# The down projection of an int8-weight feed-forward block: eight row tiles with stationary activations, or Strassen's seven products with stationary weights

## The chip, the cores and the metric

One Trainium2 chip, eight cores, one program on all of them. Each core computes 1024 token rows of the output by itself, with no traffic between cores. The metric is the device time of the slowest core in microseconds; for the kernel before it is 1541.48 us, the median of three runs (1540.86 to 1542.0).

## The reference

A transformer layer on x of shape 4 x 2048 x 2048, float32:

```
x = x + attention(layernorm(x))
h = layernorm(x)
gate = silu(h @ Wg.T),  up = h @ Wu.T          # Wg, Wu: 5632 x 2048
y = x + (gate * up) @ Wd.T                     # Wd: 2048 x 5632
W = (wq.astype(float32) - 128) * scale[:, None]   # wq int32 in 0..255, one scale for each output
```

The change touches the last line alone: of act = gate * up (1024 x 5632 for a core) and Wd, with the scales s_down and the residual x (x1 in the code).

## The kernel before, in words

Five programs run side by side, one for each of PE, DVE, ACT, POOL (GpSimd) and SP, and meet at semaphores. Attention and the output projection come first; from about 576 us on come the parts whose functions end in `_second`.

**Gate and up projection.** 44 iterations i (`NM`), even ones for gate and odd ones for up, each with Strassen's seven products M5, M3, M1, M2, M4, M6, M7 (`product`, line 1440) of eight matmuls. The four blocks of weights B22, B12, B11, B21 come by DMA from SP into a ring of four int32 buffers (`weights`, line 1337), ACT makes bf16 of them (`cast`, line 1721), DVE forms the five sums and differences (`blend`, line 1581), and results are put together on DVE (lines 1629 to 1659) and ACT (1739, 1771). In odd iterations DVE writes the product of gate and up (`gated`, line 1591) into `act`, which has hidden units on its partitions and the 1024 tokens along it. 44 such tiles stay in SBUF.

**Down projection before.** Four rounds ds of 512 output columns, with the eight PSUM banks as eight tiles of 128 tokens. The tokens are stationary: a matmul loads a 128x128 piece of `act` and moves 512 columns of weights past it. 44 matmuls of 512 columns go into each bank: 8 x 4 x 44 = 1408 in all (`tensor_second`, lines 1483 and 1513). Weights come in 88 pieces of 128x1024 int32 over the same four buffers; DVE casts each to bf16 (`cast`, line 1540) into a ring of 12, eight pieces ahead. A finished bank is multiplied by the scale (line 1678) and added to the residual (line 1681) on DVE. ACT issues the loads of the residual tiles (`residual`, line 1786) and the stores of results (line 1796). PE starts a bank of the next round as soon as DVE has read it.

**What sets the order.** Every queue is written out by hand: the order of calls in `tensor_second`, `vector_second`, `scalar_second`, `sync_second` and `gpsimd_second` is the order in which an engine works, and a wait holds all that stands behind it on the same engine. DMA transfers issued from SP go out in that order too.

Of the kernel before, what the change touches and what calls it, by code (L numbers as in the profile page):

```python
# [15 lines left out]
DM = 2048  # L16
# [130 lines left out]
def memory(nc):  # L147
# [116 lines left out]
    al.free(*["ps_m%d" % i for i in range(8)])  # L264
    m.ps_y = [None] * 8
    for i in (6, 7, 0, 1, 2, 3, 4, 5):
        m.ps_y[i] = ps("ps_y%d" % i, [128, 512])
# [142 lines left out]
def sync_program(e, d, m, s):  # L410
# [8 lines left out]
    for n in range(2, NT):  # L419
# [903 lines left out]

def sync_second(e, d, m, s):

    def weights(n):
# [21 lines left out]
    for n in range(STG, PIECES + 88):  # L1348
        weights(n)


def gpsimd_second(e, d, m, s):
# [5 lines left out]
    e.wait_ge(*s.x1_out[0].at(6))  # L1358
    e.wait_ge(*s.x1_out[1].at(7))
    e.wait_ge(*s.pe.at("m", NM - 1, M7))  # L1360
    e.dma_start(out=m.sdbc[:, :], in_=d.s_down_b).then_inc(*s.s_down_in.dma("s_down"))
# [6 lines left out]
def tensor_second(t, d, m, s):  # L1368
# [107 lines left out]
    for ds in range(4):  # L1476
        g0 = PIECES + ds * 22

        def part(s0, s1, tt):
            for sec in range(s0, s1):  # L1480
                for j in range(2):
                    hc = sec * 2 + j
                    i = t.matmul(m.ps_y[BANKS_Y[tt]][:, :], m.act[hc][:, tt * 128:(tt + 1) * 128],
                                 m.ring[(g0 - PIECES + sec) % RING][:, j * 512:(j + 1) * 512], start=(hc == 0), stop=(hc == NH - 1))
            return i

        for sec in range(4):
            t.wait_ge(*s.dve.at("cast", g0 + sec))
        for tt in range(8):
            if ds:  # L1490
                t.wait_ge(*s.dve.at("y", (ds - 1) * 8 + tt))
            elif tt == 0:
                t.wait_ge(*s.dve.at("c11", NM - 2))
            elif tt == 3:
                t.wait_ge(*s.act.at("c5", NM - 1))
            elif tt == 4:
                t.wait_ge(*s.act.at("c2", NM - 1))
            elif tt == 5:
                t.wait_ge(*s.dve.at("c21", NM - 1))
            elif tt == 6:  # L1500
                t.wait_ge(*s.dve.at("c22", NM - 1))
            elif tt == 7:
                t.wait_ge(*s.dve.at("c11", NM - 1))
            i = part(0, 4, tt)
        i.then_inc(*pe.up("used", g0))
        for sec in range(1, 4):
            pe.also("used", g0 + sec)
        for sec in range(4, 18):
            t.wait_ge(*s.dve.at("cast", g0 + sec))
            for j in range(2):  # L1510
                hc = sec * 2 + j
                for tt in range(8):
                    i = t.matmul(m.ps_y[BANKS_Y[tt]][:, :], m.act[hc][:, tt * 128:(tt + 1) * 128],  # L1513
                                 m.ring[(g0 - PIECES + sec) % RING][:, j * 512:(j + 1) * 512], start=False, stop=False)
            i.then_inc(*pe.up("used", g0 + sec))
# [169 lines left out]
def scalar_second(a, d, m, s):  # L1685
# [75 lines left out]
    for i in range(NM):  # L1761
# [124 lines left out]
```

## Time and profile of the kernel before

| | |
|---|---|
| median of three runs | 1541.48 us (1540.86 to 1542.0) |
| profiled execution, span of the slowest core | 1539.4 us (cores: 1535.7 to 1539.4) |
| PE busy | 1503.6 us, 98% of the span |
| DVE busy | 878.3 us, 57% |
| ACT busy | 641.7 us, 42% |
| POOL busy | 140.4 us, 9% |
| DMA | 215.14 MB, mean 140 GB/s |
| down projection on PE | 1231.1 to 1535.1 us |

The page is one execution, seen on its slowest core. Its own time is the span; the runs that are timed lie about 2 us above it. Busy shares are averages over stages with different limits, so the stage that the change touches has to be read by itself.

### The profile page before, as it was taken

The page shows a single profiled execution, that of the slowest core. Times are in us where ns is not written, and L with a number is a line of the kernel's source. Part 1 is how long each engine was busy: PE and PEld are TensorE (multiplying, and loading weights), DVE is VectorE, ACT ScalarE, POOL GpSimd, SP SyncE. Part 2 cuts the span into 40 slices and gives each one's busy share as a digit, 9 for nine tenths or more (in the row PEclk, how much of TensorE's full clock was granted, in tenths as well). Part 3 has the DMA queues.
Part 4 walks back from the last instruction along what each step waited for, and adds up shares of the span by engine and source line. Part 5 has one row for each costly group of instructions (what it writes and reads, how often), then busy time and mean ns, then how long its engine had stood idle before and what let it go on. Part 6 is the DMA issues. An engine that isn't in the chain of part 4 may idle for free.

```text
span 1539.4 us, 27871 instructions; the slowest of 8 cores (1535.7 to 1539.4 us)
## 1 busy us (share of the span) xinstructions
PE 1503.6 (98%) x8856; PEld 757.4 (49%) x8856; DVE 878.3 (57%) x1610; ACT 641.7 (42%) x1024; POOL 140.4 (9%) x323
## 2 busy tenths in 40 slices
PE   7899999999999999999999999999999999999998
PEld 5555544456666664444444444444444444444443
DVE  6855448555665534566676676766767634242412
ACT  4744326666666662226554555445554400000000
POOL 0000004124433440000000000000000000000000
PEclk9999999999999999999999999999999999999999
DMA  9961051002131226445655555565555597767651
GB/s 215 243 150 49 1 92 32 15 15 43 30 56 29 34 66 178 171 159 160 185 186 168 164 167 180 182 184 165 165 168 189 174 292 232 232 187 228 189 162 55
DMA packets 58252, 215.14 MB, mean 140 GB/s; under 512 B 7424, under 2 KB 7680, under 8 KB 53376
## 3 DMA queue, kind: packets, MB, share of 16 engines
q1 hardware_dynamic: 42848, 164.34, 34.0%
q0 software_dynamic: 5904, 32.25, 10.3%
q10 hardware_dynamic: 9360, 16.78, 3.9%
q8 instruction: 77, 1.26, 0.3%
q14 instruction: 63, 0.52, 0.1%
HBM read 219.34 MB, written 16.78 MB: 153 GB/s over the span
## 4 chain that ended last, share of the span: by engine, by line
PE 90%; DVE 3%; DMA 2%; issue 2%; ACT 2%; DVEq 0%; POOL 0%; ACTq 0%; SPq 0%; POOLq 0%
PE ps_m__59 L1440 4%; PE ps_m__58 L1440 4%; PE ps_m__55 L1440 4%; PE ps_m__56 L1440 4%; PE ps_m__60 L1440 4%; PE ps_m__57 L1440 4%; PE ps_m__54 L1440 4%; PE ps_m__61 L1440 4%; PE ps_cx__41 L812 3%; PE ps_f__45 L724 3%; PE ps_cq__30 L581 2%; PE ps_v__28 L617 2%; PE ps_y__64 L1513 2%; PE ps_y__66 L1513 2%; PE ps_y__62 L1513 2%
## 5 line engine op out<-in xcount | busy, mean ns | idle before, releaser
L1540 DVE TENSOR_SCALAR ring<-stg 128x1024 bf16<-128x1024 int32 x88 | 59.2, 692 | 158.8 <-PE ps_y__65 L1513 89.5
L500 POOL TENSOR_TENSOR p<-p,mask__2 128x64 bf16<-128x64 bf16 (+1 forms) x256 | 95.5, 377 | 151.6 <-ACT p L1297 148.2
L1730 ACT ACTIVATE gate<-c,sgate_c__8 128x512 bf16<-128x512 f32 x88 | 63.3, 719 | 87.7 <-DVE c L1646 59.7
L1581 DVE TENSOR_TENSOR wc<-b,wc 128x1024 bf16<-128x1024 bf16 x132 | 90.5, 685 | 10.3 <-ACT b L1721 7.7
L1721 ACT ACTIVATE wc<-stg 128x1024 bf16<-128x1024 int32 x88 | 92.1, 1047 | 0.0
L1721 ACT ACTIVATE b<-stg 128x1024 bf16<-128x1024 int32 x88 | 92.0, 1045 | 0.0
L812 PE MATMUL ps_cx__41<-v,p 128*128 128x129 bf16 x832 | 87.8, 220 | 0.6 <-POOL p L500 0.3
L812 PEld LDWEIGHTS ps_cx__41<-v,p 128*128 128x128 bf16 x832 | 61.2, 97 | 38.1 <-issue 9.6
L1440 PE MATMUL ps_m__57<-xc,wc 128*128 128x512 bf16 x320 | 75.6, 379 | 0.5 <-DVE c L1629 0.5
L1297 ACT ACTIVATE p<-ps_s__42 128x512 bf16<-128x512 f32 (+3 forms) x128 | 61.8, 482 | 32.9 <-PE ps_s__42 L783 23.2
L1591 DVE SCALAR_TENSOR_TENSOR act<-c,sup_c__9,gate 128x512 bf16<-128x512 f32 x88 | 66.1, 752 | 16.3 <-DVE c L1659 4.5
L1440 PE MATMUL ps_m__59<-xc,wc 128*128 128x512 bf16 (+2 forms) x320 | 73.9, 374 | 1.2 <-ACT b L1721 1.2
L1297 ACT ACTIVATE p<-ps_s__43 128x512 bf16<-128x512 f32 (+4 forms) x128 | 60.9, 476 | 33.6 <-PE ps_cx__46 L812 13.0
L1440 PE MATMUL ps_m__58<-xc,wc 128*128 128x512 bf16 (+2 forms) x320 | 73.9, 374 | 0.6 <-DVE c L1639 0.6
L1440 PE MATMUL ps_m__56<-xc,wc 128*128 128x512 bf16 x312 | 73.7, 379 | 0.0
L1440 PE MATMUL ps_m__60<-xc,wc 128*128 128x512 bf16 x304 | 71.8, 379 | 0.3 <-DVE wc L1581 0.3
L1440 PE MATMUL ps_m__55<-xc,wc 128*128 128x512 bf16 x304 | 71.8, 379 | 0.2 <-DVE c L1639 0.2
L1440 PE MATMUL ps_m__54<-xc,wc 128*128 128x512 bf16 x304 | 71.8, 379 | 0.0
L1031 DVE CAST kno<-ps_f__45 128x512 bf16<-128x512 f32 x56 | 38.4, 686 | 57.9 <-PE ps_cx__41 L812 37.1
L1440 PE MATMUL ps_m__61<-xc,wc 128*128 128x512 bf16 x296 | 69.9, 379 | 0.0
L1297 ACT ACTIVATE p<-ps_s__44 128x512 bf16<-128x512 f32 (+4 forms) x128 | 58.3, 455 | 21.1 <-PE ps_s__44 L783 11.3
L724 PE MATMUL ps_f__45<-kvT,wuk 128*128 128x512 bf16 x224 | 57.5, 378 | 0.0
(384 smaller groups left out, 2955.9 us busy)
## 6 DMA issues: line engine op xcount, KB each, us to landing
stg<-wg SPq DMA_DIRECT2D x88, 512.0 KB, 6.5
stg<-wu SPq DMA_DIRECT2D x88, 512.0 KB, 6.7
stg<-wd SPq DMA_DIRECT2D x88, 512.0 KB, 5.6
x<-x_oth SPq DMA_DIRECT2D x8, 1024.0 KB, 9.4
x<-x_own SPq DMA_DIRECT2D x8, 1024.0 KB, 12.3
wo_sb<-w_o POOLq DMA_DIRECT2D x16, 512.0 KB, 5.2
x1t<-x_own SPq DMA_DIRECT2D x8, 1024.0 KB, 5.8
x_scr<-x1t POOLq DMA_DIRECT2D x8, 1024.0 KB, 4.6
```

Source lines behind the costliest of these rows:

```text
L500: e.tensor_tensor(m.p[:, i % PRING, z0:a0 + 64], m.p[:, i % PRING, z0:a0 + 64], m.mask[:, 64 + z0 - a0:128], ALU.mult).then_inc(*pool.up(" ...
L724: i = t.matmul(out, m.wuk[g % 2][:, c, (h % 4) * 128:(h % 4 + 1) * 128], m.kvT[:, c, n * 512:(n + 1) * 512], start=(c == 0), stop=(c == 3))
L812: i_mm = t.matmul(m.ps_cx[b][:, j // 2, j % 2 * (VD + 1):(j % 2 + 1) * (VD + 1)], m.p[:, u % PRING, j * 128:(j + 1) * 128], m.v[:, h, kc, ...
L1031: v.tensor_copy(m.kno[h % KRING][:, n * 512:(n + 1) * 512], ps).then_inc(*dve.up("k", h, n))
L1297: a.activation(m.p[:, i % PRING, a0:512], m.ps_s[i % 3][:, a0:512], AF.Exp, scale=SCALE).then_inc(*act.up("exp", i))
L1440: j = t.matmul(product_bank(m, i, r)[:, cols], slot(m, i, r)[:, c * 128:(c + 1) * 128], m.xc[r][:, c, cols], start=(fresh and c == 0 and c ...
L1513: i = t.matmul(m.ps_y[BANKS_Y[tt]][:, :], m.act[hc][:, tt * 128:(tt + 1) * 128], m.ring[(g0 - PIECES + sec) % RING][:, j * 512:(j + 1) * 5 ...
L1540: v.tensor_scalar(m.ring[j % RING][:, :], m.stg[n % STG][:, :], -128.0, None, ALU.add).then_inc(*dve.up("cast", n))
L1581: v.tensor_tensor(slot(m, i, r)[:, :], x[:, :], y[:, :], op).then_inc(*dve.up("mix", i, r))
L1591: v.scalar_tensor_tensor(m.act[hc][:, a * 512:(a + 1) * 512], c[:, :], m.sup_c[:, hc:hc + 1], m.gate[:, b, a * 512:(a + 1) * 512], ALU.mul ...
L1721: a.activation(out[:, :], m.stg[n % STG][:, :], AF.Copy, bias=-128.0).then_inc(*act.up("cast", n))
L1730: a.activation(m.gate[:, b, ta * 512:(ta + 1) * 512], c[:, :], AF.Silu, scale=m.sgate_c[:, i + b:i + b + 1]).then_inc(*act.up("silu", i, w ...
```

## The change

Output columns are split into eight strips (`NP`), each of two halves of 128 columns; tokens into two halves of 512; the 44 tiles of hidden units into pairs, 22 even and 22 odd. Each strip is one 2x2 block product by Strassen's seven products. The weights are stationary, 512 tokens move, and a product is accumulated over 22 pairs in one bank. The 22 pairs are cut into five groups of 4, 4, 4, 5 and 5, so that a strip is 5 x 7 runs of four or five matmuls. 

- Weights: a block of a group is 128x512 or 128x640 int32, loaded by SP into six buffers; ACT casts all of them, DVE makes five blends for each group.
- Tokens: DVE makes, once and for all strips, four sums or differences for each group; a fifth, for M7, is made by POOL in place.
- Results: DVE and ACT put the four blocks together in SBUF (output columns on partitions), ACT scales them, DVE turns blocks of 32x32 and adds the residual; POOL issues the stores, for the last strip SP.
- The residual of a strip is loaded by SP, in eight DMAs for both token halves, ahead of the strip's 13th block of weights.
- The output has another layout; the host puts it back in order.

```diff
-RING = 12
-AHEAD = 8
+NP = 8
+DSTG = 6
+GROUPS = ((0, 4), (4, 8), (8, 12), (12, 17), (17, 22))
+NG = len(GROUPS)
+ND = NP * NG
...
+def columns(m, c0, c1, odd, half):
+    tile, k0 = (m.low, 0) if c0 < 16 else (m.high, 16)
+    return tile[:, 2 * (c0 - k0):2 * (c1 - k0), half * 512:(half + 1) * 512].rearrange("p (k two) f -> p k two f", two=2)[:, :, odd, :]
...
 def sync_second(e, d, m, s):
+    def down_weights(j):
+        n, blk = j // 4, j % 4
+        c0, c1 = GROUPS[n % NG]
+        if j >= DSTG:
+            e.wait_ge(*s.act.at("down cast", j - DSTG))
+        else:
+            e.wait_ge(*s.act.at("cast", PIECES - 4 + (0, 1, 1, 2, 3, 3)[j]))
+        e.dma_start(out=m.dstg[j % DSTG][:, 0:(c1 - c0) * 128],
+                    in_=d.wd[n // NG, blk, :, c0 * 128:c1 * 128]).then_inc(*s.dstg_in[j % DSTG].dma(j))
+    def residual(p):
+        for a in range(2):
+            if p == 0:
...
+            else:
+                e.wait_ge(*s.dve.at("y", p - 1, "c11" if a == 0 else "c22"))
+            src = d.x1_scr[a * 512:(a + 1) * 512, :].rearrange("(b t) f -> t b f", t=32)
+            for q in range(4):
+                f0 = 512 * q + 64 * p
+                e.dma_start(out=m.x1r[a][32 * q:32 * q + 32, :, :],
+                            in_=src[:, :, f0:f0 + 64]).then_inc(*s.x1_in[a][q].dma(p))
...
+    for j in range(4 * ND):
+        if j % (4 * NG) == 12:
+            residual(j // (4 * NG))
+        down_weights(j)
...
 def gpsimd_second(e, d, m, s):
+    for g, (c0, c1) in enumerate(GROUPS):
+        e.wait_ge(*s.dve.at("sum", g, M5))
+        for a, b in spans(c0, c1):
+            x = columns(m, a, b, 1, 0)
+            e.tensor_tensor(x, x, columns(m, a, b, 1, 1), ALU.subtract).then_inc(*s.pool.up("difference", g))
+    for p in range(NP - 1):
+        for which in ("c12", "c21", "c22", "c11"):
+            results(e, d, m, s, p, which, s.y_out[which])
...
 def tensor_second(t, d, m, s):
+    def down_product(p, g, r):
...
+        if p == 0:
+            if r == M7:
+                t.wait_ge(*s.pool.at("difference", g))
+            elif r in (M5, M1, M2, M6):
+                t.wait_ge(*s.dve.at("sum", g, r))
...
+        for c in range(c0, c1):
+            i = t.matmul(down_bank(m, p, r)[:, :], down_slot(m, n, r)[:, (c - c0) * 128:(c - c0 + 1) * 128], operand(m, r, g, c),
+                         start=(c == 0), stop=(c == 21))
+        i.then_inc(*pe.up("down", n, r))
+    for p in range(NP):
+        for g in range(NG):
+            for r in (M5, M3, M1, M2, M4, M6, M7):
+                down_product(p, g, r)
...
 def vector_second(v, d, m, s):
+    def final(p, which):
+        a, b = OUT[which]
+        v.wait_ge(*s.act.at("down scaled", p, which))
+        after()
+        v.transpose(m.turned[:, :], m.t[which][:, :]).then_inc(*dve.up("down turned", p, which))
+        after()
+        for q in range(4):
+            v.wait_ge(*s.x1_in[a][q].at(p))
+        v.tensor_add(...).then_inc(*dve.up("y", p, which))
...
@@ last iteration of gate and up
-            cast(PIECES + 2)
-            cast(PIECES + 3)
+            token_sum(0, M5)
+            token_sum(0, M1)
+            down_blend(0, M4)
...
+    for n in range(ND):
+        p, g = n // NG, n % NG
+        if p == 0:
+            for r in (M5, M1, M2, M6):
+                token_sum(g + 1, r)
+                down_blend(n + 1, {M5: M3, M1: M1, M2: M4, M6: M6}[r])
+            down_blend(n + 1, M7)
+        elif g < NG - 1:
+            for r in (M3, M1, M4, M6, M7):
+                down_blend(n + 1, r)
+        if g == 0 and p:
+            final(p - 1, "c12")
+            final(p - 1, "c21")
+        if g == 1 and p:
+            final(p - 1, "c22")
+            final(p - 1, "c11")
+        if g < NG - 1:
+            continue
...
+        v.tensor_add(t12, down_bank(m, p, M3)[:, :], t11).then_inc(*dve.up("down c12", p))
...
+        v.tensor_add(t11, down_bank(m, p, M7)[:, :], t11).then_inc(*dve.up("down c11", p))
+    for which in ("c21", "c22", "c11"):
+        final(NP - 1, which)
...
 def scalar_second(a, d, m, s):
+    for n in range(ND):
+        p, g = n // NG, n % NG
+        down_cast(n + 1, B22)
+        if g == 0 and p:
+            scaled(p - 1, "c22")
+            scaled(p - 1, "c11")
+        if g == NG - 1:
...
+        down_cast(n + 1, B12)
+        down_cast(n + 1, B11)
...
+        down_cast(n + 1, B21)
```

Between the first and the last of the eight combinations in `vector_second` (c12, c22 less, c22 and m3, c11 less, c21, c11 and m1, c22, c11) stand the five blends of the next strip's first group. `down_blend` and `down_cast` use 11 slots for seven products, so an item waits until PE has done the run 11 places before it.

## Rows read from the trace of the kernel before

**Rows 1.** The page: busy shares, and the chain that ended last

```profile
PE 1503.6 (98%) x8856; PEld 757.4 (49%) x8856; DVE 878.3 (57%) x1610; ACT 641.7 (42%) x1024; POOL 140.4 (9%) x323
...
PE 90%; DVE 3%; DMA 2%; issue 2%; ACT 2%; DVEq 0%; POOL 0%; ACTq 0%; SPq 0%; POOLq 0%
```

**Rows 2.** Busy time by stretch of the down projection: us, PE, PEld, DVE, ACT, POOL (instructions), PEclk, DMA, GB/s

```profile
1231.30:1535.30 304.00, 303.84 (x1408) 137.59 (x1406) 101.35 (x150) 0.00 (x0) 0.53 (x1) 1.00 0.65 198
```

**Rows 3.** Timeline, last iteration of gate and up, and the end: start us, us

```profile
1226.99 0.69 DVE L1639 TENSOR_TENSOR c<-ps_m__57,c 128x512 f32<-128x512 f32 x1 [1.31 <-ACT c L1739]
...
1231.08 1.89 PE L1483 MATMUL ps_y__68<-ring,act 128*128 128x512 bf16 x8
...
1234.50 0.75 DVE L1591 SCALAR_TENSOR_TENSOR act<-c,sup_c__9,gate 128x512 bf16<-128x512 f32 x1 [0.17 <-DVE c L1659]
...
1533.25 1.89 PE L1483 MATMUL ps_y__65<-ring,act 128*128 128x512 bf16 x8
...
1536.78 0.42 DVE L1681 TENSOR_TENSOR y<-y,x1r 128x256 f32<-128x256 f32 x1
```

**Rows 4.** By line: duration in ns, shortest, median, longest; first and last start

```profile
L1035 DVE TENSOR_TENSOR first_sq<-kno x8: 425/425/426, 292.6 to 312.9; 128x512 bf16<-128x512 bf16 x8
...
L1581 DVE TENSOR_TENSOR wc<-b,wc x132: 678/682/694, 653.0 to 1218.4; 128x1024 bf16<-128x1024 bf16 x132
...
L1681 DVE TENSOR_TENSOR y<-y,x1r x33: 425/693/694, 1296.1 to 1536.8; 128x512 f32<-128x512 f32 x31, 128x256 f32<-128x256 f32 x2
...
L1020 DVE TENSOR_TENSOR qa<-ps_qp__35,cos x8: 1223/1225/1225, 230.1 to 271.9; 128x1024 f32<-128x1024 f32 x8
...
L1739 ACT ACTIVATE c<-ps_m__59 x6: 597/597/597, 704.2 to 1190.0; 128x512 f32<-128x512 f32 x6
...
L1721 ACT ACTIVATE wc<-stg x88: 1039/1047/1052, 626.5 to 1211.3; 128x1024 bf16<-128x1024 int32 x88
```

**Rows 5.** Groups of POOL by line and shape: busy us, mean ns

```profile
L500 POOL TENSOR_TENSOR p<-p,mask__2 128x64 bf16<-128x64 bf16 x128 | 38.9, 304 | 66.6 <-ACT p L1297 65.3
L475 POOL TENSOR_TENSOR qr<-qa,qb 128x512 bf16<-128x512 f32 x8 | 10.2, 1274 | 29.6 <-PE ps_q__34 L699 17.6 <-DVE qb L1022 8.1 <-DVE q L1014 3.9
```

**Rows 6.** DVE and POOL at the same moment: two timelines, two lines of DVE

```profile
239.30 1.27 POOL L476 TENSOR_TENSOR qr<-qa,qb 128x512 bf16<-128x512 f32 x1
...
239.75 0.85 DVE L1010 CAST qs__22<-qsf__23 128x16 bf16<-128x16 f32 x1
...
L1010 DVE CAST qs__22<-qsf__23 x8: 175/962/975, 239.8 to 281.0; 128x16 bf16<-128x16 f32 x8
...
443.20 1.21 POOL L500 TENSOR_TENSOR p<-p,mask__2 128x128 bf16<-128x128 bf16 x3 [1.11 <-ACT p L1297]
...
444.04 0.66 DVE L1035 TENSOR_TENSOR ksq<-kno 128x512 bf16<-128x512 bf16 x1
```

**Rows 7.** DMA: packets of the page; issues of line 1337; transfers; packets, 344 to 347 and from 1537

```profile
q1 hardware_dynamic: 42848, 164.34, 34.0%
...
L1337 SPq DMA_DIRECT2D stg<-wd x88: 327/328/1232, 1210.6 to 1481.9; - x88
...
stg<-wd SPq DMA_DIRECT2D x88, 512.0 KB, 5.6
...
q1 hardware_dynamic: 32, 0.00, 0.7%
...
q10 hardware_dynamic: 288, 0.26, 31.0%
...
y<-y ACTq DMA_DIRECT2D x4, 256.0 KB, 2.1
```

**Rows 8.** Stretches around two gaps of PE, columns as in rows 2

```profile
74.00:77.60 3.60, 0.72 (x21) 0.55 (x16) 2.35 (x9) 3.40 (x4) 0.00 (x0) 0.97 0.99 207
77.60:80.80 3.20, 2.97 (x23) 2.52 (x24) 0.76 (x2) 2.80 (x7) 0.00 (x0) 0.50 0.97 272
...
279.00:282.20 3.20, 0.91 (x11) 0.67 (x11) 2.01 (x3) 3.12 (x5) 0.00 (x0) 1.00 0.74 146
282.20:285.60 3.40, 3.40 (x10) 1.22 (x8) 0.31 (x1) 2.89 (x5) 0.00 (x0) 0.50 0.00 0
```

More of the change, by code:

```diff
@@ L263, in memory @@
         m.ps_m[i] = ps("ps_m%d" % i, [128, 512])
[L264 to L267, printed above, removed]
     return m
@@ L292, in __init__ @@
         self.stg_in = [c("stg_in%d" % i) for i in range(STG)]
-        self.s_down_in = c("s_down_in")
-        self.x1_in = [c("x1_in%d" % i) for i in range(8)]
-        self.y_out = [c("y_out%d" % i) for i in range(4)]
+        self.dstg_in = [c("dstg_in%d" % i) for i in range(DSTG)]
+        self.x1_in = [[c("x1_in%d_%d" % (i, q)) for q in range(4)] for i in range(2)]
+        self.y_out = {which: c("y_out_" + which) for which in ("c12", "c21", "c22", "c11")}
+        self.y_last = {which: c("y_last_" + which) for which in ("c12", "c21", "c22", "c11")}
     def leave(self):
@@ L1347, in sync_second, with results @@
             weights(tt)
-    for n in range(STG, PIECES + 88):
+    for n in range(STG, PIECES):
         weights(n)
+    for j in range(4 * ND):
[3 more added lines that the diff above has]
+    for which in ("c12", "c21", "c22", "c11"):
+        results(e, d, m, s, NP - 1, which, s.y_last[which])
+    for which in ("c12", "c21", "c22", "c11"):
+        e.wait_ge(*s.y_out[which].at(NP - 2))
+        e.wait_ge(*s.y_last[which].at(NP - 1))
+def results(e, d, m, s, p, which, out):
+    a, b = OUT[which]
+    e.wait_ge(*s.dve.at("y", p, which))
+    e.dma_start(out=d.y_out[p, a, b, :, :], in_=m.t[which][:, :]).then_inc(*out.dma(p))
 def gpsimd_second(e, d, m, s):
@@ L1356, in gpsimd_second, with spans @@
         e.dma_start(out=d.x1_scr[tt * 128:(tt + 1) * 128, :], in_=m.x1t[tt % 2][:, :]).then_inc(*s.x1_out[tt % 2].dma(tt))
[L1358 to L1361, printed above, removed]
+    for g, (c0, c1) in enumerate(GROUPS):
[4 more added lines that the diff above has]
+    for p in range(NP - 1):
+        for which in ("c12", "c21", "c22", "c11"):
+            results(e, d, m, s, p, which, s.y_out[which])
+def spans(c0, c1):
+    return ((c0, 16), (16, c1)) if c0 < 16 < c1 else ((c0, c1),)
 def o_bank(tt, ds):
@@ L1474, in tensor_second @@
         product(i, M7)
[L1476 to L1515, printed above, removed]
-        for sec in range(18, 22):
-            t.wait_ge(*s.dve.at("cast", g0 + sec))
-        if ds == 0:
-            t.wait_ge(*s.dve.at("act", NM - 1, "c11"))
-        for tt in range(8):
-            part(18, 22, tt).then_inc(*pe.up("y", ds * 8 + tt))
-        for sec in range(18, 22):
-            pe.also("used", g0 + sec)
@@ L1660, in vector_second @@
         gated(i, "c11", c5)
[L1661 to L1682 removed]
+    t11, t12, t22, t21 = m.t["c11"][:, :], m.t["c12"][:, :], m.t["c22"][:, :], m.t["c21"][:, :]
@@ L1776, in scalar_second @@
         cast(i + 1, B11)
+        if i == NM - 1:
+            down_cast(0, B22)
+            down_cast(0, B12)
+            down_cast(0, B11)
         silu(i, "c12", m.c3)
         cast(i + 1, B21)
+        if i == NM - 1:
+            down_cast(0, B21)
         if i:
@@ L1883 @@
         b, rows = sels[core]
-        y[b][rows] = np.asarray(res.results[core]["y"], dtype=np.float32)
+        y[b][rows] = token_rows(np.asarray(res.results[core]["y"], dtype=np.float32))
     return y
```

278 lines of the change are left out of this document (206 added, 72 removed).

## The prediction, made before the change was run

> **What bounds the kernel now.** I read the page first: PE is busy for 98% of the span and holds 90% of the chain that ended last [rows 1]. So PE sets the time, and an instruction that PE no longer has to issue is worth its full spacing, as long as nothing else makes PE wait. Then the stretch that is changed: 1408 matmuls fill 303.84 of 304.0 us, with the clock at 1.00 (2.4 GHz), DVE a third busy, ACT idle, the DMA engines at 0.65 [rows 2]. That is 215.8 ns a matmul, with no gap. The timeline gives the ends: PE starts the down projection at 1231.1 and finishes at 1535.1, DVE's last addition ends at 1537.2, and the last store ends the span at 1539.4, so 4.3 us lie behind PE [rows 3]. The span, 1539.4, is 2.1 below the median of the runs, 1541.5; I add the sum to the median. A measurement of this kernel can tell about 0.2%, 3 us, from no change.
>
> **Matmuls: -38.0 us.** A strip has 7 x 22 = 154, eight strips 1232, 176 fewer: 176 x 0.2158 = 38.0. A group of four pairs is 28 matmuls, 6.04 us, one of five 7.55, a strip 33.2. This is the whole gain; all else is what may make PE wait.
>
> **Strip 0, preparing tokens on DVE.** A bf16 sum of two SBUF tiles takes 0.425 us for 512 elements and 0.682 for 1024 [rows 4], so 0.5 ns an element: 0.49 for 640, 1.21 for 2048, 1.47 for 2560. In the last iteration of gate and up, DVE's c22 part ends at 1227.7 [rows 3]. Behind it now stand, in the written order: sums M5, M1 and blend M4 (2.85, to 1230.5); c11 part, c21 and gating (2.2, to 1232.7); sum M2, blend M6 (1.65, to 1234.3); c22 and gating (1.6); sum M6, blend M7 (1.65, to 1237.6); c11 and gating (1.6, to 1239.2). Before, that last gating ended at 1235.25 [rows 3]. From there one loop prepares each of groups 1 to 4: four sums and five blends, 7.0, 7.0, 9.05 (this group's sums are split 2048 + 512) and 8.35, together 31.4 against PE's 6.04 to 7.55 a group. DVE ends at 1270.6, the last M7 run at 1271.7; PE without waits would end strip 0 at 1231.1 + 33.2 = 1264.3. That is +7.4. DVE then is late with the next blends (2.1) and the first six combinations (6 x 0.72): M2 of strip 1, whose bank they free, waits 2.7. **+10.1 if POOL disturbs nobody.**
>
> **Strip 0, the differences on POOL.** POOL takes 0.304 us for 64 elements and 1.27 for 512 [rows 5], 2.17 ns an element, so 4.6 for 2048, 5.7 for 2560, and 4.6 + 1.27 for the split group: 25.4 in all. If they ran beside DVE, they would be hidden. They don't look as if they could. A DVE cast of 16 elements takes 0.175 us, but 0.96 in most cases, and the one at 239.75 ends at 240.60 with the POOL instruction begun at 239.30 (to 240.57) [rows 6]. A sum of two SBUF tiles, 0.425 else, takes 0.66 at 444.04, while POOL's third mask product runs [rows 6]. One waits for the other's whole data phase. Here POOL wants five phases of some 4.4 to 5.6 us in a stretch where nearly all that DVE does is sums of two SBUF tiles, so the times add. Difference 0 costs 2.9 (c11 part and c21 read PSUM and run beneath it; the gating waits): groups 1 to 4 start at 1242.1 instead of 1239.2. Their loops grow to 11.4, 11.4, 14.65 and 13.95, together 51.4: DVE ends at 1293.5, PE's M7 at 1294.6, +30.3, and with the 2.7 behind it **+33.0**. I take this value, since two forms of the block are in the rows; +10.1 is the other end.
>
> The Trainium skill states the same of long instructions: "SBUF — State Buffer", section "Who interferes with whom", has a DVE instruction with two SBUF inputs and a GpSimd instruction that reads SBUF exclude each other, the later one fully blocked. By that rule the term is 33.0, without it 10.1; rows 6 show it for instructions up to 1.3 us.
>
> **Strips 1 to 7, a wait in SP's queue.** This step I weigh most. SP waits for the last readers of the residual buffers, the final addition of c11 and that of c22 of the strip before, and only then issues eight residual loads, and only behind these the weights of group 3. Up to there everything has been loaded ahead: groups 0 to 2, which PE uses up at 3 x 6.04 = 18.1 us after a strip's start (t = 0). When is c11 final? PE gives M7 of the strip before at t = 0. DVE still has c11 less to c11 with the blends among them, to 3.9. ACT scales c11 (0.6, to 4.6) and behind that casts the blocks B12, B11, B21 of group 1, 0.6 each, to 6.4 (0.597 for 512 elements, 1.047 for 1024) [rows 4]. DVE's blends of group 1 follow them and end at 7.8. Then two finals: a turn of 512 f32 elements, not in this trace, at most like one of 1024 (1.22) and at least like a 512-element bf16 instruction (0.43); I take 0.69, as the nearest in elements and type; the addition 0.69 [rows 4]; with their waits 1.6 each, to 11.0. Then five blends of group 2 (2.1) and two finals: c11 is final at 16.3 (15.2 to 18.4 by the ends of the turn).
>
> Eight loads of 128 KB follow, in rows of 256 bytes, 32 packets for each DMA engine and load. The issue alone is 0.33 each [rows 7], 2.6. Packets: 16 of 128 bytes and 16 completions take 0.7% of 16 engines for 3 us, 10.5 ns each; 256 of 1 KB (and 32 completions) 31.0% of 2.4 us, 46 ns [rows 7]. On the line between, 256 bytes are 15 ns; stores and the other core's traffic run beside, so I take 20: 32 x 8 x 0.020 = 5.1. Ends: 2.6 (issue) and 11.8 (46 ns). Then a block of weights: a 256 KB transfer lands in 2.1 alone, a 512 KB one in 5.6 at the median [rows 7]; I take 2.7. Then its cast, 0.8. 16.3 + 5.1 + 2.7 + 0.8 = 24.9: PE waits 6.8, say 7 us. Ends: 15.2 + 2.6 + 2.1 + 0.8 = 20.7, a wait of 2.6; 18.4 + 11.8 + 5.6 + 0.8 = 36.6, a wait of 18.5. The blocks behind land 0.8 to 1.0 apart, faster than PE's runs of 1.08, so it is one wait in a strip, and nothing later in the strip gives it back: all that DVE and ACT do hangs on PE again.
>
> The Trainium skill ("DMA: Bandwidth & Descriptors", section "Why small descriptors are slow (HBM only)") gives 27% overhead at 256 bytes. On large packets' price (34.0% of 16 engines over the span for 42848 packets of q1, 195 ns for 3.8 KB [rows 7]) that is an estimate of 16.5 ns a packet, and the sum would be 6 us lower over seven strips.
>
> PE's clock: behind gaps of 2 to 3 us the clock stood at 0.50 (1.2 GHz) for 3.2 and 3.4 us of work, then at 1.00 again [rows 8]. Such a stretch costs half its length, 1.7 us, for each wait. So 7 x (7 + 1.7) = **+61**.
>
> **The end: +6.** Behind the last M7 DVE has c11 (the combinations run to 2.95), then the finals of c21, c22 and c11: 3 x 1.6, to 7.8; then 2.2 for the last store: 10.0 against 4.3.
>
> **At nothing:** ACT's casts and copies, 16.5 of 33.2 us in a strip; DVE, 11.3 + 5.9 + 6.4 = 23.6; DMA, 63 MB in 270 us or more, where before 0.65 of the engines moved 198 GB/s [rows 2]; POOL's issues and stores, whose buffers are needed a strip later. With the waits gone, DMA would be next.
>
> **Sum:** -38.0 + 33.0 + 61 + 6 = +62: 1541.5 + 62 = 1603.5, in short 1604.
>
> **Rivals.**
> A, the forecast (waits in strips 1 to 7, POOL blocks DVE): 0.58.
> B, the same without the block: 33.0 becomes 10.1, so 1581. For it: rows 6 show short instructions, and POOL may get its turns in DVE's idle moments. 0.17.
> C, the residual loads are dear: at twelve or more us a wait and a clock stretch, 7 x 13.7 = 96: 1639, and more at the upper end. For it: no row has 256-byte rows, and I count an issue of 512 rows like one of 128. 0.11.
> D, on the other side: SP's wait costs nothing, because c11 is final early enough. It decides at t = 18.1 - 0.8 - 2.7 - 5.1 = 9.5; then -38.0 + 10.1 + 6 = -22, 1520. Against it: DVE would have to have its 23.6 us of strip work arranged 7 us earlier, and the order is written out. 0.10.
> E, like D but with POOL's block: -38 + 33 + 6 = +1, 1542, no change. 0.04.
> That the change doesn't do what it says would show as 1408 matmuls; the loops leave no room for it.
>
> **Numbers.** 1604, from A. The range takes A with its ends (waits from 4 to 12), B and part of C: 1558 to 1652. Slower is A, B and C, 0.86; E is 0.04; D is 0.10.
>
> **What would show it.** Right: 1232 matmuls at 215.8 ns while PE runs; PE idle before M5 of group 3 of strips 1 to 7, released by ACT's cast, that by a transfer, and SP's residual loads issued some 16 us after a strip's start; strip 0 some 63 us long, with DVE sums of several us wherever POOL runs. Wrong: strips 1 to 7 of 33 us each; sums of 1.2 us beside POOL; or PE waiting at other places, such as the banks at a strip's start.

## The result, and the profile after

The changed kernel takes 1624.49 us (median of four, the lowest 1623.23) against 1541.28: a ratio of 1.0534, 95% interval 1.0517 to 1.055, so 83 us slower. The profiled execution lasts 1623.4 us on its slowest core, core 7, against 1539.4. In some executions one die ran at a lower clock; medians below can include them, ratios and the ranges that are given leave them out, so where the two disagree the ratio counts.

The page after, its busy shares, the chain, and the transfers of down weights (compare [rows 1]):

```profile
PE 1488.1 (92%) x8680; PEld 743.8 (46%) x8680; DVE 977.9 (60%) x1808; ACT 771.6 (48%) x1232; POOL 195.6 (12%) x356
...
PE 73%; DVE 9%; DMA 5%; issue 5%; ACT 3%; SPq 2%; POOL 1%; DVEq 1%; ACTq 0%; POOLq 0%
...
dstg<-wd SPq DMA_DIRECT2D x96, 256.0 KB, 3.6
dstg<-wd SPq DMA_DIRECT2D x64, 320.0 KB, 5.6
```

PE has 176 matmuls fewer, as the change says, and PE's share of the chain fell from 90% to 73%. What it waited for in the down projection, and the one long wait of SP's queue in the same stretch (engine, line, who released it; us in total, times, longest):

```profile
PE ps_m__57 L1589 <- POOL low L1432: 13.4, 1, 13.4
PE ps_m__58 L1589 <- ACT dw L1909: 10.7, 1, 10.7
...
PE ps_m__62 L1589 <- ACT dw L1909: 8.8, 1, 8.8
PE ps_m__55 L1589 <- DVE dw L1664: 3.9, 1, 3.9
...
SPq L1387 <- DVE t L1697: 78.3, 7, 11.3
```

Seven waits for ACT's cast, one in each of strips 1 to 7, 68.8 us in all; one for GpSimd; and two of 3.8 and 3.9. L1387 is `residual`'s wait in SP's queue. The same by stretch: strips 0, 1 and 2, and what lies behind the last matmul (columns as in [rows 2]), and last the 4 us behind the stall of strip 2:

```profile
1233.90:1295.30 61.40, 39.75 (x156) 15.98 (x155) 51.75 (x59) 12.81 (x21) 38.41 (x6) 0.83 0.42 106
1295.30:1342.60 47.30, 36.06 (x156) 15.49 (x155) 21.62 (x43) 16.88 (x27) 2.20 (x4) 0.86 0.60 167
1342.60:1387.40 44.80, 35.35 (x156) 15.38 (x155) 20.42 (x42) 16.30 (x26) 2.16 (x4) 0.89 0.60 176
1612.70:1623.40 10.70, 0.00 (x0) 0.00 (x0) 6.88 (x11) 2.06 (x3) 0.00 (x0) 0.69 0.20 74
...
1370.30:1374.30 4.00, 4.00 (x10) 1.39 (x11) 1.17 (x3) 2.21 (x3) 0.00 (x0) 0.50 0.98 296
```

Each full strip should last 33.2. The span adds up: matmuls -38.0, strip 0 61.4 - 33.2 = +28.2, strips 1 to 7 (317.4 in all, against 7 x 33.2) +85.0 (77 to 88 on the eight cores), the end 10.7 - 4.3 = +6.4, and 2.8 because the slowest core happens to start later (1233.9 against 1231.1; the eight cores start between 1228.9 and 1233.9). Together +84.4, against 1623.4 - 1539.4 = 84.0.

**A stall of strips 1 to 7**, in the timeline of strip 2, which starts at 1342.5:

```profile
1342.52 1.03 PE L1589 MATMUL ps_m__57<-sum,dw 128*128 128x512 bf16 x4
...
1357.87 0.69 DVE L1697 TENSOR_TENSOR t<-turned,x1r 128x512 f32<-128x512 f32 x1 [0.38 <-DVE turned L1693]
...
1358.63 5.79 SPq L1391 DMA_DIRECT2D x1r<-x_scr  x8
...
1364.53 7.35 SPq L1376 DMA_DIRECT2D dstg<-wd  x8
1369.39 0.74 ACT L1909 ACTIVATE dw<-dstg 128x640 bf16<-128x640 int32 x1 [18.66 <-DMA dstg<-wd]
1370.27 2.29 PE L1589 MATMUL ps_m__57<-sum,dw 128*128 128x512 bf16 x5 [9.45 <-ACT dw L1909]
```

Read it downwards, with t counted from the strip's start. DVE ends c11 of the strip before at t = 16.0. SP issues the eight residual loads in 5.8 us, only then the weights. The first block is there 4.9 later and is cast in 0.8; PE, which had work for 18.1 us (its last matmul ends at 18.3), goes on at t = 27.8, at half the clock: 10 matmuls fill the next 4.0 us where 18 would fit (the last row of the windows above). The other DMA rows of that stretch:

```profile
q1 hardware_dynamic: 4617, 1.96, 75.0%
...
dstg<-wd SPq DMA_DIRECT2D x7, 320.0 KB, 6.3
x1r<-x_scr SPq DMA_DIRECT2D x8, 128.0 KB, 5.2
```

**Strip 0**, DVE and POOL side by side. Three of GpSimd's differences (L1432) and the DVE instructions that begin just behind them:

```profile
1231.77 4.90 POOL L1432 TENSOR_TENSOR low<-low 128x2048 bf16<-128x2048 bf16 x1 [532.80 <-DVE sum L1680]
1232.67 4.28 DVE L1664 TENSOR_TENSOR dw<-db,dw 128x512 bf16<-128x512 bf16 x1
...
1246.34 4.10 POOL L1432 TENSOR_TENSOR low<-low 128x2048 bf16<-128x2048 bf16 x1 [9.68 <-DVE sum L1680]
...
1246.45 5.07 DVE L1682 TENSOR_TENSOR sum<-low 128x2048 bf16<-128x2048 bf16 x1
...
1256.41 19.94 POOL L1432 TENSOR_TENSOR low<-low 128x2048 bf16<-128x2048 bf16 x1 [5.97 <-DVE sum L1680]
1256.53 1.21 DVE L1682 TENSOR_TENSOR sum<-low 128x2048 bf16<-128x2048 bf16 x1
```

A blend of 0.42 takes 4.28 and a sum of 1.21 takes 5.07: they wait for GpSimd. The third difference goes the other way: DVE runs back to back at its usual 1.21, and GpSimd needs 19.94 for what took 4.10 before. PE waits for this difference (the 13.4 above), and DVE in its turn stands idle for 6.9 us, for a cast that waits for PE. The last difference holds DVE up again; a blend of 0.48 takes 5.31:

```profile
1279.37 1.34 DVE L1664 TENSOR_TENSOR dw<-dw,dw 128x640 bf16<-128x640 bf16 x1 [6.92 <-ACT dw L1909]
...
1281.69 6.27 POOL L1432 TENSOR_TENSOR high<-high 128x2560 bf16<-128x2560 bf16 x1
...
1283.00 5.31 DVE L1664 TENSOR_TENSOR dw<-db,dw 128x640 bf16<-128x640 bf16 x1
```

### The profile page after: what moved, and what is told of

Same layout as the page of the kernel before. It is cut to its first block, busy times and chain, and to the rows that moved or that the text cites. A ratio compares the mean times of both kernels' runs of the same rounds, so it can differ in the third digit from the quotient of the medians.

```text
span 1623.4 us, 29245 instructions; the slowest of 8 cores (1610.1 to 1623.4 us)
## 1 busy us (share of the span) xinstructions
PE 1488.1 (92%) x8680; PEld 743.8 (46%) x8680; DVE 977.9 (60%) x1808; ACT 771.6 (48%) x1232; POOL 195.6 (12%) x356
## 4 chain that ended last, share of the span: by engine, by line
PE 73%; DVE 9%; DMA 5%; issue 5%; ACT 3%; SPq 2%; POOL 1%; DVEq 1%; ACTq 0%; POOLq 0%
PE ps_m__60 L1519 4%; PE ps_m__59 L1519 4%; PE ps_m__56 L1519 4%; PE ps_m__61 L1519 4%; PE ps_m__58 L1519 4%; PE ps_m__57 L1519 4%; PE ps_m__55 L1519 4%; PE ps_m__62 L1519 4%; PE ps_cx__42 L827 3%; PE ps_f__46 L739 3%; DMA dstg<-wd 2%; SPq L1391 2%; PE ps_v__29 L632 2%; DMA x<-x_oth 2%; PE ps_cq__31 L596 1%
## 5 line engine op out<-in xcount | busy, mean ns | idle before, releaser
L1664 DVE TENSOR_TENSOR dw<-db,dw 128x512 bf16<-128x512 bf16 (+1 forms) x120 | 62.2, 518 | 115.9 <-ACT db L1909 105.5
L1909 ACT ACTIVATE dw<-dstg 128x512 bf16<-128x512 int32 (+1 forms) x80 | 53.1, 664 | 153.7 <-DMA dstg<-wd 135.5
L1432 POOL TENSOR_TENSOR low<-low 128x2048 bf16<-128x2048 bf16 x4 | 32.9, 8246 | 548.5 <-DVE sum L1680 548.5
L1312 ACT ACTIVATE p<-ps_s__44 128x512 bf16<-128x512 f32 (+4 forms) x128 | 60.9, 476 | 33.6 <-PE ps_cx__47 L827 13.0
L1909 ACT ACTIVATE db<-dstg 128x512 bf16<-128x512 int32 (+1 forms) x80 | 53.3, 666 | 41.7 <-DVE dw L1664 37.9
## 6 DMA issues: line engine op xcount, KB each, us to landing
x<-x_oth SPq DMA_DIRECT2D x8, 1024.0 KB, 10.2
```

What stands on the lines that cost most here:

```text
L1312: a.activation(m.p[:, i % PRING, a0:512], m.ps_s[i % 3][:, a0:512], AF.Exp, scale=SCALE).then_inc(*act.up("exp", i))
L1432: e.tensor_tensor(x, x, columns(m, a, b, 1, 1), ALU.subtract).then_inc(*s.pool.up("difference", g))
L1664: v.tensor_tensor(down_slot(m, n, r)[:, cols], x[:, cols], y[:, cols], op).then_inc(*dve.up("down mix", n, r))
L1909: a.activation(out[:, cols], m.dstg[j % DSTG][:, cols], AF.Copy, bias=-128.0).then_inc(*act.up("down cast", j))
```

## The experiments

For each of the two large terms a theory stood against rivals: S (what SP's queue holds back makes the seven stalls) against L (a price of the loads themselves) and W (a want of bandwidth), and B (DVE and GpSimd shut each other out) against N (GpSimd is only slow).

### The residual later, and the differences elsewhere

`e1_loads_late` fetches a strip's residual ahead of the next strip's first block:

```diff
-        if j % (4 * NG) == 12:
-            residual(j // (4 * NG))
+        if j % (4 * NG) == 0 and j:
+            residual(j // (4 * NG) - 1)
```

> The residual of a strip (eight loads with 256-byte rows) is fetched ahead of the next strip's first block of weights, not ahead of this strip's 13th: by then the sum that it waits for is long done. Theory S (the SP queue's wait holds the weights of group 3 back): the seven stalls of strips 1 to 7 (9.7 us idle and 2.3 of half clock each, 84.3 in all) go, strips last 33.2, time 1624.5 - 84 = 1540, within 3. Rival L (the loads cost by themselves: 5.8 us of issues and an occupied DMA ring, wherever they stand): each strip still stalls 2 to 6 us, now at its first groups, time 1555 to 1585. Rival W (the weights of group 3 are late for want of bandwidth, not for the wait): nothing gained, 1615 to 1625.

1538.06 us, ratio 0.997 (0.9934 to 1.0006). Strips 2 to 6 last 33.2 on every core, strip 1 34.0, strip 7 33.4; no wait over 0.6 us is left in them. Strips 1 and 2, and PE's one wait from strip 1 on (core 4):

```profile
1290.40:1324.40 34.00, 33.42 (x156) 15.00 (x155) 20.95 (x42) 16.56 (x27) 2.20 (x4) 1.00 0.79 223
1324.40:1357.60 33.20, 33.20 (x156) 15.05 (x155) 19.99 (x41) 16.07 (x26) 2.16 (x4) 1.00 0.83 234
...
PE ps_m__55 L1590 <- DVE t L1825: 0.6, 1, 0.6
```

The loads are the same, on the same queue and in the same packets. The seven stalls are SP's queue, and S holds against L and W.

`e2_diff_dve` lets DVE compute M7's differences:

```diff
-            e.tensor_tensor(x, x, columns(m, a, b, 1, 1), ALU.subtract).then_inc(*s.pool.up("difference", g))
+            elif r == M7:
+                v.tensor_sub(x12, x12, x22).then_inc(*dve.up("sum", g, r))
```

> The five differences for M7 of strip 0 are computed by VectorE instead of GpSimd, the rest is the kernel after. Theory B (VectorE and GpSimd shut each other out of SBUF): GpSimd's sums no longer stretch (one took 19.9 us) and VectorE's no longer take 4 to 5 us; strip 0 carries about 13 us of VectorE work more than matmuls hide in place of 28.7: 61.4 becomes 45 to 49 us, time 1608 to 1612. Rival N (GpSimd was only slow and the sums of VectorE are the bound): the five differences add 7 us to VectorE's own chain and nothing is gained, time 1622 to 1634.

1612.72, ratio 1.0429 (1.0335 to 1.0523). Strip 0 lasts 42.9 on all eight cores instead of 60.7 to 61.4, less than the 45 to 49 expected: DVE takes on 7 us of work and strip 0 is 18 shorter. The time is all the same 0.7 above the expected range. Of the gain, about 1 us comes back in strip 1 (35.2 in `e3_both` against 34.0 in `e1_loads_late`), and in this execution cores 6 and 7 ran stretches of strips 2 to 6 at a clock of 0.81, and core 6 is the slowest; cores 0 to 5 end between 1595 and 1603.

`e3_both` makes both edits.

> Both edits: the residual fetched ahead of the next strip, and the M7 differences on VectorE. If the two costs are separate (theory S with B) their gains add: 1624.5 - 84 - 14 = 1526, within 4, and so faster than the kernel before by 15. With S and N: 1538 to 1548. With L and B: 1541 to 1571.

1523.72, ratio 0.9877 (0.9809 to 0.9944): 1.2% faster than the kernel before. Strips 0, 1 and 2 of its slowest core:

```profile
1232.00:1274.90 42.90, 36.86 (x156) 13.40 (x155) 42.16 (x60) 13.03 (x21) 0.00 (x0) 1.00 0.54 144
1274.90:1310.10 35.20, 33.52 (x155) 14.90 (x154) 22.62 (x45) 16.45 (x27) 2.17 (x4) 1.00 0.76 230
1310.10:1343.30 33.20, 33.20 (x155) 15.09 (x154) 20.23 (x42) 16.06 (x26) 2.16 (x4) 1.00 0.79 239
```

DVE is busy 42.16 of 42.9 us: strip 0 is now exactly as long as DVE's work, and with strip 1's 2.0 the preparation, the five differences included, costs 11.7 us beyond matmuls. From strip 2 on PE never stops.

### The stall taken apart

`e4_wait_only` keeps SP's wait at the 13th block and moves the loads alone to where `e1_loads_late` has them (`waits=False` leaves out the waits of `residual`, `loads=False` its loads):

```diff
+        if j % (4 * NG) == 0 and j:
+            residual(j // (4 * NG) - 1, waits=False)
         if j % (4 * NG) == 12:
-            residual(j // (4 * NG))
+            residual(j // (4 * NG), loads=False)
```

> The SP queue still waits ahead of the 13th block of each strip for the two sums of the strip before, but nothing is loaded there: the eight loads stand ahead of the next strip's first block. It splits the stall into wait and loads. Theory S by the measured parts (the wait ends 16.0 into the strip, issue and landing of a block 3.6, cast 0.9, need at 18.1): the stall falls from 9.7 to about 2.4 us and its clock part from 2.3 to at most 1.2, so 7 x 3.0 = 21 above the kernel without the wait: 1561, between 1550 and 1572. Rival (the wait alone sets the stall, the loads are hidden in it): 1610 to 1625. Rival (the loads alone do it, a wait to 16 us is covered by the six blocks in flight): 1538 to 1545.

1595.76, ratio 1.0327 (1.0249 to 1.0405): none of the three. Part of it is the clock again (0.81 for 122 us on the slowest core), but core 6, which had no such stretch, still needs 39.9 a strip, 6.7 above 33.2 where I had 3.0. Its timeline shows why the split isn't clean. The stall before M5 of group 3 is 2.4 to 3.6 us, against the 2.4 expected. In strip 2, SP's issue of the 13th block, and its cast:

```profile
1349.33 5.59 SPq L1376 DMA_DIRECT2D dstg<-wd  x8
...
1352.72 0.74 ACT L1914 ACTIVATE dw<-dstg 128x640 bf16<-128x640 int32 x1 [11.25 <-DMA dstg<-wd]
```

With no residual loads ahead, this block lands in 3.7 us at the median of strips 1 to 7 on all cores (3.0 to 5.8); in the changed kernel it is 5.1 (4.5 to 6.7). But the wait has used up what was loaded ahead, and now the loads, put where they had been free, delay the first block of the next strip: ACT waits 6.3 us for it, its copies of banks are late behind it, and PE waits 1 and 0.8 us more for the banks at the strip's start. Half-clock stretches of 3.4 us around the stalls are most of the rest of the 6.7. A place in a queue is free only as long as the lead is there.

`e5_loads_only` takes the wait away and leaves the loads in place, from the kernel of `e2_diff_dve`. To make room for the doubled tiles a row carries 128 bytes instead of 256, and the kernel leaves half of the residual out; so do the two that build on it:

```diff
-    m.x1r = [at("x1r%d" % i, [128, 16, 64], F32, 192 + 4 * i) for i in range(2)]
+    m.x1r = [at("x1r%d" % i, [128, 16, 32], F32, 192 + 2 * i) for i in range(4)]
...
-                e.wait_ge(*s.dve.at("y", p - 1, "c11" if a == 0 else "c22"))
+                e.wait_ge(*s.dve.at("y", p - 2, "c11" if a == 0 else "c22"))
```

> Base: the kernel with M7's differences on VectorE (1612.7). The residual tiles are doubled, so that the SP queue no longer waits ahead of the 13th block for the sums of the strip before, while its eight loads stay there. To make room each load fetches 32 of the 64 columns (128 bytes a row instead of 256, the same number of packets), and both halves of a strip's columns add the same 32: half of the residual is left out. The forecast's model (a hold of the SP queue costs nothing where the loads could start by 9.5 us into the strip; without the wait they start some 2 us in) expects no stall: 1524, within 4. Rival L (the loads and the 4096 packets have a price of their own at this place): a stall of 2 to 5 us a strip stays, 1540 to 1565.

1527.57, ratio 0.9906 (0.9888 to 0.9923), within 4 of `e3_both`. Three cores have the strips of `e3_both`, a fourth loses 1.4 us in strip 1, and four lose up to 2.6 us in several strips: the loads start 5 us into the strip, not 2, and that is near the point from which they cost.

`e8_wait_c21` and `e9_wait_c12` look for that point. They hold the loads of the same kernel until an earlier final sum of the strip before:

```diff
+                e.wait_ge(*s.dve.at("y", p - 1, "c21"))
                 e.wait_ge(*s.dve.at("y", p - 2, "c11" if a == 0 else "c22"))
```

> As the run with doubled residual tiles and 128-byte rows, with one wait put back ahead of the loads: for the second final sum of the strip before (c21), which ends 10.5 us into the strip instead of 14.1 and 16.0 for the two of the changed kernel. It tests the point from which a hold of the SP queue costs. By the forecast's 9.5 us the stall is about 1 us a strip, with 0.5 to 1.7 of half clock: 7 to 19 above the run without it. If the point lies beyond 11 us, it costs nothing, within 3 of that run; if it lies before 7 us, 28 or more above it.

1569.18, ratio 1.0175 (1.0158 to 1.0191), 41.6 above `e5_loads_only`. The forecast's 9.5 us is refuted. Strip 3 on core 7, which starts at 1356.1:

```profile
1366.64 5.63 SPq L1395 DMA_DIRECT2D x1r<-x_scr  x8
1372.38 8.47 SPq L1376 DMA_DIRECT2D dstg<-wd  x9
...
1377.47 0.74 ACT L1910 ACTIVATE dw<-dstg 128x640 bf16<-128x640 int32 x1 [13.22 <-DMA dstg<-wd]
```

The hold ends at t = 10.5, issues take 5.7, the landing 5.1, and PE goes on 0.8 behind the cast, at t = 22.1, 4.0 late. So a hold costs from about 18.1 - 11.6 = 6.5 on, read with rows of 128 bytes; in the changed kernel the same stretch, with rows of 256, is 27.8 - 16.0 = 11.8.

> As the run with doubled residual tiles and 128-byte rows (1527.6), with a wait ahead of the loads for the first final sum of the strip before (c12), which ends 8.65 us into the strip. The run that waited for c21 (10.5 us) resumed PE at 22.1: 10.5 of hold, 5.7 of issues, 5.0 of landing, 0.8 of cast, so that a hold costs from 18.1 - 11.5 = 6.6 on. By that the stall here is 2.0 us idle and 0.5 to 1.7 of half clock a strip, 18 to 27 in all: 1545 to 1555. By the forecast's point of 9.5 us it costs nothing: 1525 to 1531.

1545.7 to 1553.7, ratio 1.007 (1.0049 to 1.0091), some 18 to 26 above `e5_loads_only`: the corrected point holds, 9.5 doesn't. It is an edge, though: in the profiled execution cores 0, 3, 4 and 7 end at 1525 to 1531, the other four at 1540 to 1544.

`e10_pool_queue` moves the loads with their wait to the GpSimd queue, from the kernel of `e2_diff_dve`; nothing else stands behind them there:

```diff
     for p in range(NP - 1):
+        residual(p)
         for which in ("c12", "c21", "c22", "c11"):
             results(e, d, m, s, p, which, s.y_out[which])
+    residual(NP - 1)
```

> Base: M7's differences on VectorE (1612.7). The eight loads of a strip's residual, with their wait for the sums of the strip before, move from the SP queue to the GpSimd queue, behind the stores of that strip; they are issued at the same point of the strip as in the changed kernel, but no weights stand behind them. Theory S (what costs is what the SP queue holds back): the seven stalls go, 1524 to 1532. Rival L (the loads themselves, 4096 packets of 256 bytes in flight beside the weights, cost wherever they are issued): 2 to 5 us a strip, 1538 to 1560. Rival G (512 rows a load take GpSimd so long to issue that the residual is late for the next strip's sums): over 1560, with PE waiting for the sums of VectorE.

Two executions took 1521.07 and 1523.22, with before at 1539.85, too few for an interval. The same eight loads, with the same wait, at t = 17:

```profile
1325.64 0.54 POOL L1403 DMA_DIRECT2D y<-t  x1 [1.35 <-DVE dw L1658]
1326.17 5.22 POOL L1424 DMA_DIRECT2D x1r<-x_scr  x8
```

Strips 2 to 6 last 33.2 on every core. Place in the strip, wait and bytes are those of the changed kernel, and the queue differs. One more thing does, though. Packets in the 8 us behind these issues, then in the stall of the changed kernel:

```profile
DMA packets 903, 2.04 MB, mean 254 GB/s; under 512 B 144, under 2 KB 144, under 8 KB 903
...
DMA packets 4750, 2.38 MB, mean 203 GB/s; under 512 B 4294, under 2 KB 4294, under 8 KB 4749
```

On the GpSimd queue a strip's residual stands in the trace as 256 packets of 4 KB, not as 4096 of 256 bytes. So this run alone doesn't part the queue from the packets; `e1_loads_late` does, with the old packets on SP's queue and no stall. The loads land in 10.2 us there and the weights beside them in 9.2, in place of 5.2 and 6.3, and PE doesn't notice: no weights wait for their issue behind the loads.

### DVE and GpSimd

`e6_pool_beside` adds to `e3_both` five subtractions of 128x2048 on GpSimd, issued where the differences had been:

```diff
+        e.tensor_tensor(m.unused[:, :, :], columns(m, c0, c1, 0, 0), columns(m, c0, c1, 1, 1), ALU.subtract)
```

> Base: the kernel with both edits (1523.7), where VectorE computes all of strip 0's sums. Added: GpSimd subtracts five tiles of 128x2048 into memory that no matmul reads, each issued when VectorE has finished a group's first sum, as the M7 differences were. Nobody waits for it, so what it costs is what it takes from VectorE. Theory B (each blocks the other, and a back-to-back VectorE is the one that goes on): some VectorE operations of strip 0 last 4 to 5 us, where GpSimd has started in a gap of VectorE, and one GpSimd subtraction lasts over 10 us; PE loses 4 to 14 us in strip 0, time 1528 to 1538. Rival N (no exclusion; the long times were waits for data): VectorE's operations last as before, 1523 to 1525.

1544.26, ratio 1.0018 (1.0008 to 1.0027). Strip 0 grows from 42.9 to 50.3 on every core, by 7.4, inside the 4 to 14 of B; DVE instructions of 4.34 and 5.08 us stand beside the first two subtractions, and the third lasts 29.0. N falls:

```profile
1245.92 5.08 DVE L1685 TENSOR_TENSOR sum<-low 128x2048 bf16<-128x2048 bf16 x1
...
1257.10 28.98 POOL L1437 TENSOR_TENSOR unused<-low 128x2048 bf16<-128x2048 bf16 x1 [7.17 <-DVE sum L1683]
```

The time is above the range all the same, for a reason of my edit: its scratch tile shares memory with t21, so ACT's copy has to wait for the last subtraction, and that wait is 13.6 us in strip 1:

```profile
ACT t L2016 <- POOL unused L1437: 13.6, 1, 13.6
```

"Nobody waits for it" was wrong, but it shows once more what a starved GpSimd costs whoever needs it.

`e7_pool_pieces` cuts the differences into pieces of 128x512, from the kernel of `e1_loads_late`:

```diff
-        for a, b in spans(c0, c1):
+        for a in range(c0, c1):
+            b = a + 1
```

> Base: the residual fetched ahead of the next strip, M7's differences on GpSimd (1538.1). GpSimd computes each difference in pieces of 128x512 instead of 128x2048 and 128x2560: 22 instructions instead of 6. Theory P (the block holds for one instruction and passes to the other engine at its end): VectorE waits at most 1.3 us for a piece, and GpSimd gets in between two operations of a back-to-back VectorE, so the third difference ends after about 9 instead of 24 us and the stall of 12 us before M7 of group 2 is gone: 1524 to 1530. Rival Q (GpSimd only gets in where VectorE pauses, however small its piece): the stall before M7 of group 2 stays within 2 us of 12, while VectorE's own delays shrink from 4 to about 1 us: 1532 to 1538.

1537.75, ratio 0.9975 (0.9965 to 0.9984), next to 1538.06 with whole ones. Neither P nor Q is right alone. The third difference on core 4, then the one on core 2 of the same execution:

```profile
1260.77 14.90 POOL L1434 TENSOR_TENSOR low<-low 128x512 bf16<-128x512 bf16 x1 [3.70 <-DVE sum L1682]
...
1259.62 6.00 POOL L1434 TENSOR_TENSOR low<-low 128x512 bf16<-128x512 bf16 x4 [3.70 <-DVE sum L1682]
```

On cores 0, 4 and 7 the first piece waits for 14.9 us under a back-to-back DVE (Q; strip 0 61.0 to 61.5). On the other five GpSimd gets in, piece and DVE instruction take turns, each about 1 us longer (P), and the cost moves to DVE: strip 0 57.5 to 58.2. Smaller pieces buy 3 us on five cores and none on the other three, which set the time.

### The end, and all three

`e11_two_turned` gives the last strip a second buffer for turned blocks, on `e3_both`:

```diff
-    for which in ("c21", "c22", "c11"):
-        final(NP - 1, which)
+    turn(NP - 1, "c21", m.turned)
+    turn(NP - 1, "c22", m.turned2)
+    add(NP - 1, "c21", m.turned)
+    turn(NP - 1, "c11", m.turned)
+    add(NP - 1, "c22", m.turned2)
+    add(NP - 1, "c11", m.turned)
```

> Base: both edits (1523.7). In the last strip the turned block has a second buffer, so that the waits of 0.38 us between a transpose and the addition that reads it lie under the next transpose. It tests that the tail (10.66 us from PE's last matmul to the end) is VectorE's row of transposes and additions: three waits of 0.38 make 1.1 us less, a tail of 9.5 to 9.8, time 1.1 below the kernel with both edits, 1522 to 1523. Rival (the tail ends on the stores, whatever VectorE does): a tail of 10.4 to 10.7 and no change.

The end shrinks from 10.7 or 10.8 to between 9.0 and 9.2 us on the eight cores, 1.6 to 1.8 and not 1.1, so it is DVE's row of finals. In the time of the whole kernel it can't be told from `e3_both`: ratio 0.9878 (0.9858 to 0.9897).

`e12_queue_and_tail` joins `e10_pool_queue` and this edit.

> All three edits that gained, in one kernel: M7's differences on VectorE, the residual's loads on the GpSimd queue behind the strip's stores, and the second turned buffer in the last strip. If the gains add and nothing new is late, the strips last 42.9, 35.2 and six times 33.2, the tail 9.1, and the time is 1519 to 1523, a ratio to the kernel before of 0.986 to 0.989. Rival (the loads on the GpSimd queue in the last strips delay the stores or the sums of VectorE): a tail over 10 or strips over 33.5, 1524 or more.

1519.49, ratio 0.9865 (0.9846 to 0.9883), as expected: 21 us under the kernel before and 105 under the changed one, with all 1232 matmuls and every sum in place. Its strip 0 and its end:

```profile
1230.30:1273.20 42.90, 37.14 (x153) 14.33 (x155) 42.16 (x60) 12.92 (x21) 5.17 (x8) 0.96 0.52 143
...
1508.00:1517.20 9.20, 0.02 (x1) 0.00 (x0) 6.45 (x11) 2.06 (x3) 0.00 (x0) 0.61 0.23 86
```

## Why the prediction came out as it did

The sign, the places and the chain of causes were right; one term was sized 23 us too small, and the term for strip 0 came near (33.0 against 29.0) on a mechanism that was half right.

- **Matmuls, -38.0.** Held: 1232, and strips of 33.2 wherever nothing waits.
- **Strip 0 with a block, +33.0.** Measured 28.2, and 0.8 more in strip 1 (`e1_loads_late`): 29.0. DVE's own work was put at +10.1 of it. No run has this work alone: the 11.7 of `e3_both` hold the five differences, which take 6.3 there, from start to start. That leaves about 5.4, an estimate. The sum added recorded lengths, but back to back DVE starts its next instruction 0.08 before the recorded end of the last (a sum of 1.22 takes 1.14 of the row, a blend of 0.42 takes 0.34). So GpSimd costs about 23.6, near the 22.9 of the sum, and that is luck in part, since "the times add" failed as a step. They add for the first two differences, 3.9 us each (2.9 and 4.4 in the sum), and for the last, 4.8; the fourth ran while DVE stood idle. At the third GpSimd doesn't hold DVE up, DVE holds GpSimd up, PE waits for the difference itself, and DVE then loses 6.9 behind PE. Also an undisturbed 2048-element subtraction takes about 4.05 us (`e6_pool_beside`), not the 4.6 drawn from [rows 5].
- **c11 final at t = 16.3.** 16.0. The turn takes 0.71, put at 0.69.
- **Loads 5.1 and landing 2.7.** This is the step that missed. The sum was 16.3 + 5.1 + 2.7 + 0.8 = 24.9; the trace has 16.0 + 5.9 + 4.9 + 0.9 = 27.7. The packets were priced well, 20 to 25 ns on average in strips 1 to 7 of core 7 against 20. But the issue of one load of 512 rows takes about 0.5 to 0.7 us on SP against the 0.33 of [rows 7], so the issues alone take 5.8, longer than the 5.1 that stood for issues and packets together. And each load lands 5.2 behind its issue, so that the first block of weights is asked for with packets still in flight: it is there after 4.9, not after the 2.7 put between a transfer alone and a 512 KB one. Without loads ahead it would be 3.7 (`e4_wait_only`), so 2.7 was too little for that case too. A wait is 9.8 on average (68.8 in seven) instead of 7. The half clock costs 2.0 on average instead of 1.7, because PE runs at half clock for another 2.6 to 5.4 us behind the wait. Seven strips cost 85.0, of which 0.8 belong to strip 0's late preparation: 84.2, not 61.
- **The end, +6.** 6.4, and DVE's finals are its cause (`e11_two_turned`).
- **Not in the sum:** 2.8 us for a slowest core that starts the down projection later.
- **Rivals.** B, no block, falls with `e6_pool_beside`. C, dear packets, falls with the 20 to 25 ns, and `e1_loads_late` shows the same packets at no cost to PE. D, the gain, was a sound idea with a wrong point: its 9.5 carries the same undersized landing, and the measured point is 6.5. With c11 at 16.0 either point gives the same verdict.

The terms together: -38.0 + 29.0 + 84.2 + 6.4 + 2.8 = 84.4 (the 0.8 of strip 1 counted once), where the forecast had 62. Of the 22 between them SP's queue makes 23, strip 0 takes off 4, and the late start adds 3.

On the pages that the prediction named. The block itself is in the trace: 5.07 against 1.21. That "the later one" waits (the Trainium skill, "SBUF — State Buffer", section "Who interferes with whom", which has the issue order decide) isn't how the third difference reads: DVE's instruction at 1256.53 begins after GpSimd's at 1256.41, as do all the others up to 1272.4, and they go first. (The records give an instruction's start, not the moment at which it gets at SBUF.) And for the packets the measured 20 to 25 ns stand above the estimate of 16.5 from the Trainium skill, "DMA: Bandwidth & Descriptors", section "Why small descriptors are slow (HBM only)"; the measurement decides.

## What to carry to other kernels

A wait on a queue that also feeds PE costs all that stands behind it: before you add one, count how far the queue runs ahead, and take off everything the wait is followed by (here 5.7 of issues, 5.1 of landing and 0.8 of cast), not the wait alone. Two cures were shown: to ask for the loads where the queue has its full lead (`e1_loads_late`), or another queue with the same wait and the same bytes (`e10_pool_queue`). And work that one engine does "beside" another must be checked in the trace for instructions that last longer than their kind does elsewhere: here moving 7 us of sums from GpSimd to the busier DVE made strip 0 18 us shorter.

## What the runs showed of the hardware that was not expected

- A GpSimd subtraction of two SBUF tiles of 128x2048 lasts 4.05 us, but 19.9 (29.0 in `e6_pool_beside`) while DVE runs sums of SBUF tiles back to back; DVE then loses nothing. In the group before, with the same instructions and a GpSimd start 0.22 us into the same blend, it was DVE that waited. All eight cores of the changed kernel agree on which; with small pieces they differ. What decides it stays open.
- Rows of 256 bytes cost 20 to 25 ns a packet in the residual loads, rows of 128 bytes 12.9 (`e8_wait_c21`): over these sizes the price follows the bytes more than the count.
- The same eight loads are 4096 packets of 256 bytes on SP's queue and 256 packets of 4 KB on GpSimd's (`e10_pool_queue`).
- Issuing a load of 512 rows takes 0.33 to 1.6 us on SP, about 0.5 at the median, when the queue is busy; on GpSimd 0.65 each, steadily.
- PE's clock falls to 0.50 (1.2 GHz) inside the gaps of 9 to 10 us, here 3.3 us after PE's last matmul (1360.8 to 1364.1), and comes back to 1.00 between 2.6 and 5.4 us after PE has gone on. In `e2_diff_dve` and `e4_wait_only` it stood at 0.81 for stretches of 20 to 140 us on two cores of a die; the traces don't show what set that off.
